# Attention weights in another layout, loads in another order, in a fused transformer layer on eight cores

**Profiler page.** How to read it: one execution, slowest core, us unless ns; L and a number is a source line. 1 busy time by engine, 2 the same in 40 slices (tenths; PEclk the granted TensorE clock), 3 DMA queues, 4 the chain that set the end, 5 groups by cost and what they waited for, 6 DMA issues and landing times.

```text
span 2680.8 us, 41495 instructions; the slowest of 8 cores (2657.6 to 2680.8 us)
## 1 busy us (share of the span) xinstructions
PE 2341.0 (87%) x13760; PEld 1347.2 (50%) x13760; DVE 2001.4 (75%) x2122; ACT 1700.1 (63%) x1484; POOL 396.1 (15%) x611
## 2 busy tenths in 40 slices
PE   0776778877886887878899999999999999999999
PEld 0555556666674565633344444444444444444444
DVE  1345557666665566647898998989898899999996
ACT  0243556777887788874566666666666666555553
POOL 1343323322231111000000000000000000000000
PEclk9998989988999999999899999999999999999999
DMA  9797997885446654066344444444444445555552
GB/s 194 164 142 109 139 128 105 127 120 91 56 49 107 133 76 64 25 150 130 56 71 71 71 72 72 76 72 73 71 72 71 71 75 107 111 113 107 118 110 56
DMA packets 289472, 256.26 MB, mean 96 GB/s; under 512 B 222704, under 2 KB 241520, under 8 KB 285168
## 3 DMA queue, kind: packets, MB, share of 16 engines
q0 software_dynamic: 167904, 153.11, 40.6%
q1 hardware_dynamic: 121360, 100.49, 15.4%
HBM read 365.76 MB, written 19.92 MB: 144 GB/s over the span
## 4 chain that ended last, share of the span: by engine, by line
PE 67%; ACT 9%; DVE 7%; issue 7%; DMA 4%; SPq 3%; POOL 1%; DVEq 0%; ACTq 0%; POOLq 0%
PE pq L631 32%; PE pq L661 16%; ACT u L721 4%; ACT p L726 3%; DMA lnfm<-ln 2%; SPq L1191 2%; DVE u L846 2%; DVE bst L812 2%; PE pq L518 2%; PE pf6t L476 1%; PE pf4t L538 1%; PE pf5t L538 1%; DVE rec L868 1%; PE pf7t L476 1%; PE pf7t L493 1%
## 5 line engine op out<-in xcount | busy, mean ns | idle before, releaser
L631 PE MATMUL pq<-ln2x,aw 128*128 128x512 bf16 x4096 | 920.1, 380 | 11.5 <-DVE ln2x L990 9.8
L631 PEld LDWEIGHTS pq<-ln2x,aw 128*128 128x128 bf16 x4096 | 401.3, 98 | 471.8 <-issue 20.0
L740 ACT ACTIVATE aw<-raw 128x2048 bf16<-128x2048 bf16 x192 | 402.6, 2097 | 280.6 <-PE pq L661 179.6
L846 DVE SCALAR_TENSOR_TENSOR u<-dq_sb,pq 128x1024 f32<-128x1024 f32 x320 | 355.1, 1111 | 263.1 <-PE pq L518 184.8
L661 PE MATMUL pq<-hn,aw 128*128 128x512 bf16 x2048 | 452.5, 379 | 0.0
L922 DVE TENSOR_REDUCE wsum<-raw 128x128 f32<-128x2048 bf16 x192 | 437.6, 2279 | 0.0
L744 ACT ACTIVATE sg<-raw 128x2048 bf16<-128x2048 bf16 x192 | 398.1, 2073 | 3.8 <-DVE aw L951 3.7
L721 ACT ACTIVATE u<-u,abias_sb 128x1024 f32<-128x1024 f32 x320 | 337.3, 1054 | 71.2 <-DVE u L846 70.6
L726 ACT ACTIVATE p<-u 128x1024 bf16<-128x1024 f32 x320 | 310.8, 971 | 47.9 <-ACT u L721 1.3
L661 PEld LDWEIGHTS pq<-hn,aw 128*128 128x128 bf16 x2048 | 200.6, 98 | 227.9
L1148 POOL DMA_DIRECT2D raw<-wt x192 | 101.5, 529 | 1368.9 <-ACT sg L744 871.9
(11 more groups left out here) (117 smaller groups left out, 2478.8 us busy)
## 6 DMA issues: line engine op xcount, KB each, us to landing
raw<-wt POOLq DMA_DIRECT2D x192, 512.0 KB, 5.1
xt<-x_all SPq DMA_DIRECT2D x32, 1024.0 KB, 6.7
wqh<-wq POOLq DMA_DIRECT2D x64, 512.0 KB, 7.0
wob<-wo POOLq DMA_DIRECT2D x28, 512.0 KB, 9.3
x1s<-x1h SPq DMA_DIRECT2D x32, 256.0 KB, 4.8
x1l<-x1s SPq DMA_DIRECT2D x16, 512.0 KB, 5.1
out_fm<-obuf SPq DMA_DIRECT2D x32, 256.0 KB, 3.4
x1h<-x_ofm SPq DMA_DIRECT2D x4, 1024.0 KB, 28.0
```

The lines of the kernel that those rows point to most:

```text
L631: m = e.matmul(pf(P, g % 4), chunk(P, blk, c), ln2x(P, c, tc), start=(c == 0), stop=(c == DC - 1))
L740: e.activation(out=b[f"aw{k % 4}"][:].rearrange("p (q r j) -> p q r j", q=4, r=4), in_=w4, func=AF.Abs, scale=2.0).then_inc(s["wabs"], 1)
L846: e.scalar_tensor_tensor(b[f"u{k % 2}"][:, 0:4 * w].rearrange("p (i n) -> p i n", i=4), b["dq_sb"][:].rearrange("p (i n) -> p i n", i=4)[: ...
```

**Old kernel.**

| What | Value |
|---|---|
| Time, median of 3 runs | 2681.88 us |
| Profiled execution: its own time, its span | 2682.34 us, 2680.8 us |
| Busy share: TensorE, VectorE, ScalarE, GpSimd | 87%, 75%, 63%, 15% |
| First matmul, first score matmul | 69.2 us, 158.4 us |
| Bytes by the software queue (GpSimd), share of 16 engines | 153.11 MB, 40.6% |
| Bytes by the hardware queue (SyncE), share of 16 engines | 100.49 MB, 15.4% |

**Reference program.**

```python
def attn(x):                                   # x is layernorm(hidden)
    q = rope(heads(x @ Wq)); k = rope(heads(x @ Wk)); v = heads(x @ Wv)
    k, v = repeat(k, 4), repeat(v, 4)
    s = (q @ k.T - abs(i - j) * slope[h]) / sqrt(128)
    s = where(causal, 30 * tanh(s / 30), -inf)
    return (softmax(s) @ v) @ Wo + bo
def ffn(x):                                    # x is layernorm of the sum
    gate, up = split(x @ ternary(w_gate_up).T)
    return rms_norm(silu(gate) * up) @ ternary(w_proj).T
x = x + attn(layernorm(x))
out = x + ffn(layernorm(x))
```

**Modification.** Wk and Wv are laid out on the host as 128 rows of 8192 elements, and Wq as one block of 128 rows of 2048 elements for each head, so that each load is of whole rows. Wk is loaded once token tile 1 has landed, Wv once Wk has, and the first three heads of Wq behind the rotations of unit 0. The constants and the tables for units 0 and 1 and for the first query tile go from SyncE's queue to ScalarE's, between its scalings, and rot_pt gets a semaphore of its own. SyncE's transposes of tile 0 follow the loads of the first token tiles.

```diff
--- before.py
+++ after.py
@@ -192,6 +192,10 @@
     w2 = np.asarray(ins["w_proj"], dtype=np.float32).reshape(128, DC, 4, 128, 4, 4)
     w2t = w2.transpose(1, 2, 3, 4, 0, 5).reshape(DC * 4 * 128, 2048)
     wt = np.concatenate([w1t, w2t], axis=0)
+    wq = np.ascontiguousarray(np.asarray(ins["Wq"], dtype=np.float32).reshape(DC, 128, H, 128).transpose(2, 1, 0, 3)
+                              ).reshape(H * 128, D)
+    wk, wv = (np.ascontiguousarray(np.asarray(ins[n], dtype=np.float32).reshape(DC, 128, GW).transpose(1, 0, 2)
+                                   ).reshape(128, DC * GW) for n in ("Wk", "Wv"))
     p = np.arange(128, dtype=np.int64)
     in_maps = []
     for c in range(8):
@@ -204,9 +208,9 @@
                        for o in off], axis=1)
         in_maps.append(dict(
             x_all=np.ascontiguousarray(x[b][perm, :]),
-            wq=np.asarray(ins["Wq"], dtype=np.float32),
-            wk=np.asarray(ins["Wk"], dtype=np.float32),
-            wv=np.asarray(ins["Wv"], dtype=np.float32),
+            wq=wq,
+            wk=wk,
+            wv=wv,
             wo=wot,
             bo_fm=bo_fm,
             wt=wt,
@@ -232,7 +236,7 @@
     return out
 
 
-SEMS = ("const wk wv xt0 xt1 bnst mv lnsm0 lnsm lnout tr0 tr1 qin ktab0 ktab1 qtab0 qtab1 "
+SEMS = ("const rotc wk wv xt0 xt1 bnst mv lnsm0 lnsm lnout tr0 tr1 qin ktab0 ktab1 qtab0 qtab1 "
         "kmm vmm qmm raw rot t1 t2 rope vevac wqh0 wqh1 wqh2 "
         "qk stt tanh expo mask dnmm rec ctx cst0 cst1 cxa cxb "
         "wo0 wo1 wo2 wo3 xin0 xin1 xin2 xin3 xin4 xin5 womm wores x1copy x1sq x1stat s2small s2rs ln2 x1store "
@@ -253,8 +257,8 @@
     ap = {}
     for n_, sh, dt_, kd in [
         ("x_all", [T, D], F32, EI),
-        ("wq", [D, H * 128], F32, EI), ("wk", [D, GW], F32, EI),
-        ("wv", [D, GW], F32, EI), ("wo", [H * 128, D], F32, EI),
+        ("wq", [H * 128, D], F32, EI), ("wk", [128, DC * GW], F32, EI),
+        ("wv", [128, DC * GW], F32, EI), ("wo", [H * 128, D], F32, EI),
         ("bo_fm", [128, DC], F32, EI),
         ("wt", [NBLK * 128, 2048], F32, EI), ("x_ofm", [D, OWN], F32, EI),
         ("cos_fm", [128, T], F32, EI), ("sin_fm", [128, T], F32, EI),
@@ -461,7 +465,6 @@
                 e.wait_ge(s["tr0"], 16 * (a + 1))
                 e.wait_ge(s["tr1"], 16 * (a + 1))
                 if a == 0:
-                    e.wait_ge(s["const"], 112)
                     e.wait_ge(s["wk"], 16)
             ln = b[f"lnfm{a % 2}"]
             for dc in range(DC):
@@ -499,6 +502,8 @@
             return
         r = ROPED[p]
         e.wait_ge(s["raw"], r + 1)
+        if r == 0:
+            e.wait_ge(s["rotc"], 16)
         e.matmul(part(P, bank_of(p), 256, 512), b["rot_pt_sb"][:], b[f"raw_{r % 2}"][:], start=True, stop=True
                  ).then_inc(s["rot"], 1)
 
@@ -550,6 +555,7 @@
             rotate(before)
         before = p
     rotate(before)
+    e.wait_ge(s["const"], 96)
     scores(0)
     scores(1)
     for k in range(NS):
@@ -668,7 +674,7 @@
 
 
 def act_program(e, P):
-    s, b = P.s, P.b
+    s, b, ap = P.s, P.b, P.ap
 
     def scale(t):
 
@@ -700,9 +706,20 @@
                 e.wait_ge(s["t1"], r - 1)
             e.activation(out=b[f"raw_{r % 2}"][:], in_=part(P, bank, 0, 256), func=AF.Copy).then_inc(s["raw"], 1)
 
+    e.dma_start(out=b["rot_pt_sb"][:], in_=ap["rot_pt"]).then_inc(s["rotc"], 16)
+    scale(0)
+    scale(1)
     for u in range(2):
-        scale(2 * u)
-        scale(2 * u + 1)
+        for n_, t_ in (("cosk", "cos_fm"), ("sink", "sin_fm")):
+            e.dma_start(out=b[f"{n_}{u}"][:], in_=ap[t_][:, u * 256:(u + 1) * 256]).then_inc(s[f"ktab{u}"], 16)
+    scale(2)
+    scale(3)
+    for src, dst in [("ones_sq", "ones_sq_sb"), ("blk4", "blk4_sb"), ("bo_fm", "bo_fm_sb"), ("dq", "dq_sb"),
+                     ("abias", "abias_sb"), ("mask", "mask_sb")]:
+        e.dma_start(out=b[dst][:], in_=ap[src]).then_inc(s["const"], 16)
+    for n_, t_ in (("cosq", "cos_fm"), ("sinq", "sin_fm")):
+        e.dma_start(out=b[f"{n_}0"][:].rearrange("p (c n) -> p c n", c=2),
+                    in_=ap[t_].rearrange("p (c n) -> p c n", n=512)[:, 0:2, 0:128]).then_inc(s["qtab0"], 16)
     for u in range(4):
         for p in kv_pieces(u):
             evacuate(p)
@@ -1059,14 +1076,12 @@
 
 def pool_program(e, P):
     s, b, ap = P.s, P.b, P.ap
-    w3 = "(dc p) n -> p dc n"
 
     def load_wq(n):
         h = n % H
         if n >= 3:
             e.wait_ge(s["qmm"], n - 2)
-        e.dma_start(out=b[f"wqh{n % 3}"][:].rearrange("p (dc n) -> p dc n", n=128),
-                    in_=ap["wq"][:, h * 128:(h + 1) * 128].rearrange(w3, p=128)).then_inc(s[f"wqh{n % 3}"], 16)
+        e.dma_start(out=b[f"wqh{n % 3}"][:], in_=ap["wq"][h * 128:(h + 1) * 128, :]).then_inc(s[f"wqh{n % 3}"], 16)
 
     def small(u):
 
@@ -1111,15 +1126,16 @@
         e.dma_start(out=b[f"wob{dc % 4}"][:], in_=ap["wo"][dc * 128:(dc + 1) * 128, :]).then_inc(s[f"wo{dc % 4}"], 16)
 
     e.memset(b["mhalf"][:], -0.5).then_inc(s["lnsm0"], 1)
-    e.dma_start(out=b["wkb"][:].rearrange("p (dc n) -> p dc n", n=GW), in_=ap["wk"].rearrange(w3, p=128)
-                ).then_inc(s["wk"], 16)
-    e.dma_start(out=b["wvb"][:].rearrange("p (dc n) -> p dc n", n=GW), in_=ap["wv"].rearrange(w3, p=128)
-                ).then_inc(s["wv"], 16)
-    for n in range(3):
-        load_wq(n)
+    e.wait_ge(s["xt1"], 16)
+    e.dma_start(out=b["wkb"][:], in_=ap["wk"]).then_inc(s["wk"], 16)
     e.wait_ge(s["lnsm0"], 1)
     small(0)
+    e.wait_ge(s["wk"], 16)
+    e.dma_start(out=b["wvb"][:], in_=ap["wv"]).then_inc(s["wv"], 16)
     for u in range(4):
+        if u == 1:
+            for n in range(3):
+                load_wq(n)
         small(u + 1)
         for p in kv_pieces(u):
             if p[0] == "K":
@@ -1168,8 +1184,7 @@
         e.dma_start(out=b[f"xt{t % 2}"][:], in_=ap["x_all"][t * 128:(t + 1) * 128, :]).then_inc(s[f"xt{t % 2}"], 16)
 
     def load_ktab(u):
-        if u >= 2:
-            e.wait_ge(s["rope"], ROPED[("K", u - 2, G - 1)] + 1)
+        e.wait_ge(s["rope"], ROPED[("K", u - 2, G - 1)] + 1)
         for n_, t_ in (("cosk", "cos_fm"), ("sink", "sin_fm")):
             e.dma_start(out=b[f"{n_}{u % 2}"][:], in_=ap[t_][:, u * 256:(u + 1) * 256]).then_inc(s[f"ktab{u % 2}"], 16)
 
@@ -1200,16 +1215,11 @@
 
     load_x(0)
     load_x(1)
-    for src, dst in [("rot_pt", "rot_pt_sb"), ("ones_sq", "ones_sq_sb"), ("blk4", "blk4_sb"), ("bo_fm", "bo_fm_sb"),
-                     ("dq", "dq_sb"), ("abias", "abias_sb"), ("mask", "mask_sb")]:
-        e.dma_start(out=b[dst][:], in_=ap[src]).then_inc(s["const"], 16)
-    load_ktab(0)
-    load_ktab(1)
-    load_qtab(0)
-    load_qtab(1)
     for t in range(10):
         load_x(t + 2)
         turn(t)
+        if t == 7:
+            load_qtab(1)
         if t in (5, 7):
             load_ktab(t // 2)
     for k in range(NS + 1):
```

**Effect.** Run time went up by 1.5%.

The changed kernel is slower: the ratio of its time to that of the kernel before is 1.0147, with a 95% interval of 1.0127 to 1.0167, some 39 us of 2680. The profiled execution of the changed kernel took 2734.12 us, at a span of 2732.6 us on core 3.

What follows compares the result with a forecast made beforehand. The prediction took waits before the first score matmul (first 158 us) and Wq loads during attention as what the change acts on. Gains of 27 us and 15 us make 42: 2681.9 - 42 = 2640 us, range 2610 to 2666.

Steps and rivals of the forecast that it cites:

- Ahead of the first transposes lie only two token tiles and Wk: Start: only two token tiles, then Wk in long runs, precede the first transposes; the rest comes later; part of 27 us.
- a few us: Start: taken off the lead for Wv and constants falling beside units 0 and 1, and for ScalarE's time to issue them.
- Long runs give back part of the 7.8 us that a transpose loses beside a Wq load, for 15 us: Attention: a transpose takes 15.92 us beside a Wq load, 8.12 without; long runs recover part, over two units 15 us.
- The whole lead is kept: Start, later units: each needs its own chain, so their distance stays and the start's lead survives, counted as 27 us.
- The first transposes cost 28.4 us more than a quiet set, for the traffic beside them: Start: first three transposes take 45.0 us against 16.6 for a later unit; the 28.4 us difference is put to traffic.
- my 27: Start, before the first score matmul: predicted gain of 27 us, from 28.4 us less a few us.
- The slower side: Weight loads hold queues, ScalarE delays evacuations: 10 us more at four units, start 20 earlier, 2702 us; over 1% slower: 0.04.

**Why the prediction was wrong.**

I predicted 2640 us (2610 to 2666), faster by 42 us. The change made the kernel slower by 1.47% (1.27 to 1.67), some 39 us. The main cause is weight loads in long runs in flight beside DMA transposes, in two places: Wv beside the first transposes, where issuing it behind them took the loss from 1.47% to 0.40%, and Wq beside the transposes of attention (the stretch from the first score matmul to the first FFN matmul), which took 1099.9 us instead of 1088.5. With Wv behind the first transposes and Wq in runs of 512 elements, the kernel was 0.47% faster than before (ratio 0.9953). For Wq the runs of 2048 elements are shown to be the cause, or the small number of packets that goes with them. At the start the stall came only with long runs and an early issue of Wv together; Wv in short runs issued at the same moment wasn't tried.

- **Ahead of the first transposes lie only two token tiles and Wk.** This step failed, and it is the largest. Wv is issued once Wk has landed, at 27 to 31 us, and that is in the middle of the transposes of unit 0, the first two token tiles. I had counted "a few us" for it, and on units 0 and 1 together with the constants. Beside Wv in runs of 8192 elements, the issues of the first transpose and of q_in's, the query tile's, took 25.1 to 61.8 us together over the cores, against 28.1 to 30.9 before, and the first matmul came at 78.9 us in the mean instead of 69.8. With Wv issued behind those transposes and nothing else changed, they took 13.3 to 16.4 us, the first matmul came at 43.5 us, and the ratio to the kernel before fell from 1.0147 to 1.0040: 29 us of the 39. With Wk, Wv and Wq all in their old short runs in the new order, they took 17.4 to 18.8 us and the ratio was 0.9979, so the order alone does no harm; but there Wk landed later, and Wv was issued only as q_in's issue ended. With all weights in long runs in the old order, the first matmul came at 67.1 us, so long runs alone did not harm the start either. The stall came only with the two together.
- **Long runs give back part of the 7.8 us that a transpose loses beside a Wq load, for 15 us.** This had the wrong sign. With Wq in runs of 2048 elements, 7 of 23 transposes in early attention took over 20 us, up to 31.18, where none of 21 had taken over 16.79, and attention took 1099.9 us instead of 1088.5. With Wq alone in the old runs of 128 it took 1080.9 us. With Wv late, it took 1100.2 us with runs of 2048 and 1086.6 with runs of 512. I had read the 15.92 us beside a Wq load as the price of many short packets; the runs show that fewer, longer ones hold a transpose up more.
- **The whole lead is kept.** Wrong too. With Wv late the first matmul led by 26.3 us, but the first score matmul by only 8.3. The traces show where it went: unit 1's transposes, now beside Wv and the first heads of Wq, took 35.0 us in the mean from the first issue to the last landing, against 15.6 before. Wv has to come at some time, and the next transposes pay.
- **The first transposes cost 28.4 us more than a quiet set, for the traffic beside them.** That traffic held them is borne out, and the size was fair: with Wv late they took 23.3 us in the mean from the first issue to the last landing, against 44.8 before, 21.5 less. That the first matmul then led by 26.3 us, close to my 27, is in part luck, as 4.7 us of it is an earlier start that I hadn't counted. The lead wasn't worth its size at the end.
- **The slower side.** I had named it, long runs holding the queues against the transposes, and gave it 4%. The mechanism was the right one, and its time of 2702 us was below what came (some 2721); but I had spread it over four units at 10 us each, where the bulk was one stall at the start, of up to 48.42 us on one issue.

The Trainium skill, in "DMA: Bandwidth & Descriptors", section "🔬 Queues, rings and completion order", says that each DMA engine goes round the queues and drains a whole packet from one before it turns to the next. The trace of the kernel before agrees: on its slowest core, from 44 to 52 us, beside q_in's transpose, the two queues moved one packet for one (packets, MB, share of 16 engines):

```profile
q0 software_dynamic: 1719, 1.03, 88.1%
q1 hardware_dynamic: 1721, 0.43, 43.7%
```

By these rows a packet of the weights took an engine 0.066 us. In the changed kernel the 0.69 MB that the hardware queue of SyncE moved from 30 to 82 us stood beside 144 packets of the software queue with 2.10 MB, 14.6 KB each in the mean, and at 42.9% of 16 engines' time such a packet took 2.5 us. So a turn of the weights was dearer by far. That doesn't explain the length of the stall by itself: it is 9 packets for each engine, some 22 of the 52 us. What held them up for the rest remains open.

**What to carry to other kernels.**

Long runs make a load cheap for itself and dear for small-packet work beside it: before merging a load's runs, look at what else is in flight when it is, DMA transposes above all, and try a middle length (here Wq in runs of 512 elements kept most of the gain in packets and attention lost nothing). A load that waits for another one to land is issued at a moment that the trace can tell; work out that moment and see what it falls on. When the cores of one program part by 3% at the same clock, look for a collision in the queues that each core hits at another moment, and judge a change by all the cores' marks, not by the slowest core's alone. And when a run changes how long one load takes, see whether the load that waits for it still falls beside the same work, before the two runs are compared.

**What the runs showed of the hardware.**

- Two transfers can slow each other to a crawl: Wv, 2 MB, landed after 53.6 us beside q_in's transpose and after 80.8 us in another run, but after 15.6 to 19.6 us when it was issued behind that transpose. In the last 22 us of the first of these, the DMA engines showed a busy share of 1.28 at 38 GB/s, so busy time alone doesn't tell that bytes move.
- The crawl varies by core and by execution: the same execution had q_in's issue at 12.74 us on one core and 48.42 us on another, and the span of one core lay between 2660.2 and 2724.4 us in ten executions. It goes with the moment of the load's issue: 57.7 to 88.3 us for the first two transposes' issues where Wv was issued before 30 us, 25.1 to 58.7 where it was issued later.
- It isn't only transposes: beside weights in long runs, three of four issues of plain 128 KB table loads by SyncE took 7.01 to 11.85 us, against 0.64 to 1.66 us with short runs.
- A middle length did no harm: heads of Wq in runs of 512 elements were no worse for the transposes than in runs of 128 (attention 1088.5 and 1091.4 us on the same four cores), and GpSimd's issue of one took 0.81 us against 1.21.
